# Four graph layers on eight cores: the last pair's hop by graph, its final sums in one task, gathered sums in PSUM

## The diff under test

The hop of pair 7 is summed, rounded and lowered for one graph and then the other, and each last product waits for its own graph alone. The two final sums become one VectorE task, whose steps alternate between the graphs, and one root serves both graphs. In every pair the gathered sum, scaled and added to y_out, is written back into its PSUM bank, and the rectifying step reads it there. Graph a is stored first. Paths for a bias in the bank are added too, and no pair uses them (`BIAS_IN_BANK = ()`).

```diff
 DVE_ORDER
-    sum_one:6 sum_out:5 invert_rows:7 stats_out:5 sum_one:7 bias_zero:6 moments_out:5 sum_out:6 stats_out:6 bias_zero:7
-    moments_out:6 sum_b:7 sum_a:7 make_b:7 make_a:7
+    sum_one:6 sum_out:5 invert_rows:7 stats_out:5 sum_one_a:7 sum_one_b:7 bias_zero:6 moments_out:5 sum_out:6 stats_out:6
+    bias_zero:7 moments_out:6 sum_last:7 make_a:7 make_b:7
 ACT_ORDER
-    round_hop:7 make_out:5 make_out:6
+    round_hop_a:7 round_hop_b:7 make_out:5 make_out:6
 POOL_ORDER
-    ... lower_hop:6 lower_hop:7 root_out:5 root_out:6 root_b:7 root_a:7
+    ... lower_hop:6 lower_hop_a:7 lower_hop_b:7 root_out:5 root_out:6 root_last:7
 SP_ORDER
-    store:2 store:3 store:4 store:5 store:6 store_b:7 store_a:7
+    store:2 store:3 store:4 store:5 store:6 store_a:7 store_b:7
...
+            def lower_hop_graph(b, task, rounded):
+                def go(t):
+                    pool.wait_ge(S[rounded], count(rounded, t.pair))
+                    pool.tensor_tensor(of(hop_lo, t)[:, b], of(hop_whole, t)[:, b], of(hop_hi, t)[:, b].bitcast(F32), ALU.subtract)\
+                        .then_inc(S[task], 1)
...
-            def root_graph(b, task, summed):
...
+            def root_last(t):
+                pool.wait_ge(S["sum_last"], count("sum_last", t.pair))
+                next_step(pool.tensor_tensor(variance_eps[:, N_OUT, t.pair], moments[:, N_OUT, t.pair, :, 1], eps_col[:], ALU.add))
+                pool.tensor_tensor(rstd[:, N_OUT, t.pair], variance_eps[:, N_OUT, t.pair], minus_half[:], ALU.pow).then_inc(S["root_last"], 1)
...
-            def zero_graph(b, task):
+            def zero_graph(b, task, lowered):
                 def go(t):
                     bank = take(t, task)[:, 0:F]
-                    pe.wait_ge(S["lower_hop"], t.done())
+                    pe.wait_ge(S[lowered], count(lowered, t.pair))
...
+            def round_hop_graph(b, task, summed):
+                def go(t):
+                    act.wait_ge(S[summed], count(summed, t.pair))
+                    if b == 0:
+                        free(act, "hop", t)
+                    act.activation(of(hop_hi, t)[:, b], of(hop_whole, t)[:, b], ACT.Copy).then_inc(S[task], 1)
...
+            def sum_one_graph(b, task, gathered):
+                def go(t):
+                    dve.wait_ge(S["invert_rows"], t.done())
+                    dve.wait_ge(S["copy_one"], t.done())
+                    hop = of(hop_whole, t)[:, b]
+                    dve.scalar_tensor_tensor(hop, bank_of(gathered, t)[:, 0:F], row_inv[:, t.pair, b:b + 1], hop, ALU.mult, ALU.add)\
+                        .then_inc(S[task], 1)
...
             def sum_out(t):
                 dve.wait_ge(S["gather_zero"], count("gather_zero", t.pair))
...
-                    last = dve.scalar_tensor_tensor(y, halves(bank_of("gather_zero", t))[:, b], row_inv[:, t.pair, b:b + 1], y, ALU.mult, ALU.add)
+                    last = dve.scalar_tensor_tensor(gathered, gathered, row_inv[:, t.pair, b:b + 1], of(y_out, t)[:, b], ALU.mult, ALU.add)
                 next_step(last)
-                dve.scalar_tensor_tensor(flat(of(y_out, t)), flat(of(y_out, t)), 0.0, flat(of(x3, t)), ALU.max, ALU.add).then_inc(S["sum_out"], 1)
+                dve.scalar_tensor_tensor(flat(of(y_out, t)), bank[:, :], 0.0, flat(of(x3, t)), ALU.max, ALU.add).then_inc(S["sum_out"], 1)
 
-            def sum_graph(b, task, product):
-                def go(t):
-                    dve.wait_ge(S[product], count(product, t.pair))
-                    dve.wait_ge(S["bias_zero"], t.done())
-                    y = of(y_out, t)[:, b]
-                    next_step(dve.scalar_tensor_tensor(y, bank_of(product, t)[:, 0:F], row_inv[:, t.pair, b:b + 1], y, ALU.mult, ALU.add))
-                    next_step(dve.scalar_tensor_tensor(y, y, 0.0, of(x3, t)[:, b], ALU.max, ALU.add))
-                    next_step(dve.bn_stats(stats[:, N_OUT, t.pair, b], y))
-                    dve.bn_aggr(moments[:, N_OUT, t.pair, b], stats[:, N_OUT, t.pair, b]).then_inc(S[task], 1)
+            def sum_last(t):
...
+                for b, product in enumerate(products):
+                    dve.wait_ge(S[product], count(product, t.pair))
+                    gathered = bank_of(product, t)[:, 0:F]
+                    summed[b] = step(dve.scalar_tensor_tensor(gathered, gathered, row_inv[:, t.pair, b:b + 1], of(y_out, t)[:, b], ALU.mult, ALU.add))
+                for b, product in enumerate(products):
+                    dve.wait_ge(dve_steps, summed[b])
+                    raised[b] = step(dve.scalar_tensor_tensor(of(y_out, t)[:, b], bank_of(product, t)[:, 0:F], 0.0, of(x3, t)[:, b], ALU.max, ALU.add))
+                for b in range(PAIR):
+                    dve.wait_ge(dve_steps, raised[b])
+                    taken[b] = step(dve.bn_stats(stats[:, N_OUT, t.pair, b], of(y_out, t)[:, b]))
+                for b in range(PAIR):
+                    dve.wait_ge(dve_steps, taken[b])
+                    last = dve.bn_aggr(moments[:, N_OUT, t.pair, b], stats[:, N_OUT, t.pair, b])
+                last.then_inc(S["sum_last"], 1)
...
-                make_a=make_graph(0, "make_a", "root_a"), make_b=make_graph(1, "make_b", "root_b"),
+                sum_last=sum_last, make_a=make_graph(0, "make_a", "root_last"), make_b=make_graph(1, "make_b", "root_last"),
```

More of the change, by code:

```diff
@@ L80 @@
     split_xw2:6 bias_scores:7 split_xw2:7 bias_zero:4 sum_out:4 bias_zero:5 stats_out:4 invert_rows:6 moments_out:4
-    sum_one:6 sum_out:5 invert_rows:7 stats_out:5 sum_one:7 bias_zero:6 moments_out:5 sum_out:6 stats_out:6 bias_zero:7
-    moments_out:6 sum_b:7 sum_a:7 make_b:7 make_a:7"""
+    sum_one:6 sum_out:5 invert_rows:7 stats_out:5 sum_one_a:7 sum_one_b:7 bias_zero:6 moments_out:5 sum_out:6 stats_out:6
+    bias_zero:7 moments_out:6 sum_last:7 make_a:7 make_b:7"""
 ACT_ORDER = """
@@ L109 @@
     make_out:3 round_edgesT:6 sum_edges:7 exp_edges:7 copy_one:6 round_edgesT:7 round_hop:6 copy_one:7 make_out:4
-    round_hop:7 make_out:5 make_out:6"""
+    round_hop_a:7 round_hop_b:7 make_out:5 make_out:6"""
 POOL_ORDER = """
@@ L125 @@
     weigh_edges:5 lower_edges:5 lower_hop:3 lower_hop:4 root_out:2 lower_hop:5 root_out:3 weigh_edges:6 lower_edges:6
-    weigh_edges:7 lower_edges:7 root_out:4 lower_hop:6 lower_hop:7 root_out:5 root_out:6 root_b:7 root_a:7"""
+    weigh_edges:7 lower_edges:7 root_out:4 lower_hop:6 lower_hop_a:7 lower_hop_b:7 root_out:5 root_out:6 root_last:7"""
 SP_ORDER = """
@@ L134 @@
     load_x:7 load_masks:7 load_adj_c:2 load_adj_c:3 load_adj_c:4 store:0 load_adj_c:5 load_adj_c:6 store:1 load_adj_c:7
-    store:2 store:3 store:4 store:5 store:6 store_b:7 store_a:7"""
+    store:2 store:3 store:4 store:5 store:6 store_a:7 store_b:7"""
 UNIT_SPLIT = """
@@ L173 @@
         "round_wa", "round_wb", "round_g", "round_wv", "round_w1", "round_wk", "round_two", "round_w2", "weigh_w2", "center_w2", "copy_scores",
-        "split_bias", "round_first_a", "round_first_b", "split_first_a", "split_first_b", "zero_a", "zero_b", "sum_a", "sum_b", "root_a",
-        "root_b", "make_a", "make_b", "store_a", "store_b", "load_wa", "load_wb", "load_g", "load_wv", "load_w1", "round_bias", "load_vectors", "load_b1", "load_b2", "load_ab", "load_w2", "load_wk", "load_two", "load_bias", "make_bias", "copy_bias")
+        "split_bias", "round_first_a", "round_first_b", "split_first_a", "split_first_b", "zero_a", "zero_b", "sum_last", "root_last",
+        "sum_one_a", "sum_one_b", "round_hop_a", "round_hop_b", "lower_hop_a", "lower_hop_b", "make_a", "make_b", "store_a", "store_b", "load_wa", "load_wb", "load_g", "load_wv", "load_w1", "round_bias", "load_vectors", "load_b1", "load_b2", "load_ab", "load_w2", "load_wk", "load_two", "load_bias", "make_bias", "copy_bias")
 GROUPED = ("spread", "gather_w", "mask_w", "max_w", "invert_w", "prob_w", "exp_w", "copy_w")
@@ L183 @@
     flip_x3="split_x3T", hop_two_a="split_xw2", hop_two_b="split_xw2", spread_scores="sum_edges", gather_one_a="sum_one", gather_one_b="sum_one",
-    hop_one="copy_one", hop_zero="bias_zero", gather_zero="sum_out", make_bias="copy_bias", zero_a="sum_a", zero_b="sum_b", make_g="split_g", make_mean="center_w2", make_scores="copy_scores")
+    hop_one="copy_one", hop_zero="bias_zero", gather_zero="sum_out", make_bias="copy_bias", zero_a="sum_last", zero_b="sum_last", make_g="split_g", make_mean="center_w2", make_scores="copy_scores")
 READERS = dict(
@@ L205 @@
 XW2_SLOTS = 3
+BIAS_IN_BANK = ()
 EPS_DEGREE = 1e-6
@@ L245 @@
     first_rounded=("round_first_a", "round_first_b"), first_split=("split_first_a", "split_first_b"),
-    last_product=("zero_a", "zero_b"), last_sum=("sum_a", "sum_b"), last_made=("make_a", "make_b"),
+    last_product=("zero_a", "zero_b"), last_summed=("sum_last", "sum_one_a", "sum_one_b"), last_hop_rounded=("round_hop_a", "round_hop_b"),
+    last_hop_lowered=("lower_hop_a", "lower_hop_b"), last_made=("make_a", "make_b"),
     statistics_taken=("stats_x1", "stats_x2", "stats_h", "stats_x3", "stats_out"),
```

(74 more changed lines are left out.)

## The program it belongs to

```python
def _L3_gnn_ref(X, A, Wv, bv, aw, ab, Wk, bk):
    Xw = X @ Wv + bv
    sj, si = Xw @ aw[:d, 0], Xw @ aw[d:, 0]
    e = leaky_relu(sj[:, None, :] + si[:, :, None] + ab[0], negative_slope=0.2)
    alpha_matrix = A * jnp.exp(e)
    transition = alpha_matrix / (jnp.sum(alpha_matrix, axis=-1, keepdims=True) + 1e-12)
    H = jnp.zeros(...)
    Xk = X
    for k in range(3):
        H = H + Xk @ Wk[k] + bk[k]
        Xk = jnp.einsum('bij,bjd->bid', transition, Xk)
    return relu(H)
...
x = _layernorm(x + _L3_gnn_ref(x, adj, ...), axis=-1)
```

## The kernel as it stood

| | before |
|---|---|
| median of three timed runs | 209.65 us |
| span of the profiled execution, slowest core | 206.6 us (cores 206.1 to 206.6) |
| TensorE matmul busy | 195.9 us, 95% |
| VectorE busy | 160.4 us, 78% |
| ScalarE busy | 146.4 us, 71% |
| GpSimd busy | 146.9 us, 71% |
| mean granted TensorE clock, dies 0 and 1 | 0.989, 0.987 |
| chain that ended last | PE 81%, DMA 5%, DVE 5%, SP queue 4%, POOL 2% |

### Its profile

One profiled execution on the slowest core, in us unless ns is written; L12 is line 12 of the kernel. 1 busy time (PEld: TensorE's weight loads), 2 busy tenths in 40 slices (PEclk: granted clock), 3 DMA queues, 4 the chain that ended last, 5 costly groups with the idle time before them and its releaser, 6 DMA issues.

```text
span 206.6 us, 4810 instructions; the slowest of 8 cores (206.1 to 206.6 us)
## 1 busy us (share of the span) xinstructions
PE 195.9 (95%) x1525; PEld 188.6 (91%) x1525; DVE 160.4 (78%) x527; ACT 146.4 (71%) x322; POOL 146.9 (71%) x260
## 2 busy tenths in 40 slices
PE   8899899999999999999999999999999999999940
PEld 8799899999999979999899889999999999999930
DVE  1654777686485799985999789986599995998993
ACT  5679889999983898756874874584539977757522
POOL 5396999999999988098684911287957594765783
PEclk9999999999999999999999999999999999999996
DMA  4899986567100000000000000001000023011004
GB/s 130 233 285 255 290 237 191 150 180 199 51 29 2 2 3 0 0 3 0 2 2 3 0 0 3 2 16 40 0 3 0 0 93 89 27 56 51 30 24 152
DMA packets 10261, 14.62 MB, mean 71 GB/s; under 512 B 1398, under 2 KB 5884, under 8 KB 10236
## 3 DMA queue, kind: packets, MB, share of 16 engines
q1 hardware_dynamic: 10236, 14.31, 23.7%
HBM read 12.21 MB, written 2.10 MB: 69 GB/s over the span
## 4 chain that ended last, share of the span: by engine, by line
PE 81%; DMA 5%; DVE 5%; SPq 4%; POOL 2%; issue 1%; POOLq 0%
PE bank L818 22%; PE bank L819 21%; PE bank L820 21%; DMA adj_in<-in_nodes_t 5%; PE bank L939 4%; PE bank L980 3%; PE bank L838 3%; PE bank L999 3%; SPq L614 2%; SPq L562 1%; PE bank L970 1%; PE bank L1049 1%; PE bank L848 1%; SPq L558 1%; POOL units_middle L766 1%
## 5 line engine op out<-in xcount | busy, mean ns | idle before, releaser
L818 PE MATMUL bank<-w_hi,units_split 128*128 128x256 f32 (+1 forms) x160 | 50.3, 314 | 1.6 <-DVE w_lo L1332 0.9
L819 PE MATMUL bank<-w_lo,units_split 128*128 128x256 f32 (+1 forms) x160 | 48.7, 305 | 0.0
L820 PE MATMUL bank<-w_hi,units_split 128*128 128x256 f32 (+1 forms) x160 | 48.7, 304 | 0.0
L818 PEld LDWEIGHTS bank<-w_hi,units_split 128*128 128x128 f32 x160 | 30.2, 189 | 3.0 <-DVE w_lo L1332 1.1
L820 PEld LDWEIGHTS bank<-w_hi,units_split 128*128 128x128 f32 x160 | 30.1, 188 | 1.4
L819 PEld LDWEIGHTS bank<-w_lo,units_split 128*128 128x128 f32 x160 | 30.2, 188 | 1.0
L742 POOL TENSOR_TENSOR rstd<-variance_eps,minus_half 128x2 f32<-128x2 f32 x39 | 27.3, 700 | 3.1
L1160 ACT ACTIVATE units_middle<-units_middle,offset,rstd 128x256 f32<-128x256 f32 x48 | 26.0, 592 | 4.3 <-POOL offset L745 4.1
L1370 DVE TENSOR_TENSOR units_split<-bank,units_split 128x512 fp32r<-128x512 f32 x32 | 21.5, 681 | 5.3 <-ACT units_split L1150 5.2
L1385 DVE BATCH_NORM_STATS2 stats<-units_middle 128x6 f32<-128x256 f32 x48 | 17.4, 410 | 4.1 <-POOL units_middle L766 4.1
L818 PE MATMUL bank<-wk_hi,units_split 128*128 128x256 f32 x64 | 18.4, 288 | 0.0
(11 more groups left out here) (180 smaller groups left out, 669.6 us busy)
## 6 DMA issues: line engine op xcount, KB each, us to landing
xT_in<-in_nodes_t SPq DMA_DIRECT2D x8, 256.0 KB, 8.2
x_in<-in_nodes SPq DMA_DIRECT2D x8, 256.0 KB, 3.5
out<-y_out SPq DMA_DIRECT2D x7, 256.0 KB, 2.0
adjT_in<-in_nodes_t SPq DMA_DIRECT2D x8, 128.0 KB, 7.0
adj_in<-in_nodes_t SPq DMA_DIRECT2D x8, 128.0 KB, 8.6
masks_in<-in_nodes SPq DMA_DIRECT2D x8, 128.0 KB, 5.6
adj_c<-in_nodes_t SPq DMA_DIRECT2D x8, 128.0 KB, 3.2
units_wide<-in_w SPq DMA_DIRECT2D x2, 512.0 KB, 4.4
```

The costliest lines, as they stand in the source:

```text
L818: pe.matmul(dst, rows[0], columns[0], start=start, stop=False)
L819: pe.matmul(dst, rows[0], columns[1], start=False, stop=False)
L820: return pe.matmul(dst, rows[1], columns[0], start=False, stop=stop)
```

## On the chip

About level: a run takes 0.43% less time than it did.

The changed kernel took 208.74 us, beside 209.83 us for the kernel before (medians of 22 runs each): ratio 0.9957, 95% interval [0.9941, 0.9973], so 0.43% or 0.90 us less, with 0.57 to 1.24 us inside the interval. The estimate lies above 0.3%, though the interval reaches down to 0.27%. The direction is the forecast one and the time is inside the forecast range, by 0.04 us at its lower end, but the size is not the forecast size.

What follows compares the result with a forecast made beforehand. TensorE was taken to bound the kernel until pair 7's last gathers, about 193.8 us, then VectorE to set the end. Terms -0.6 - 0.2 + 0.35 + 0.05 + 0.1 = -0.3 us gave 209.35 us, range 208.7 to 210.0.

Steps and rivals of the forecast that it cites:

- the last products were early already: Tail: last product started at 198.53 us, VectorE came at 199.74, already 0.9 us early; bringing it forward earns nothing by itself.
- The final sums: End of the tail: eight dependent VectorE instructions, 3.15 us, interleaved to an estimated 2.55 us: minus 0.6.
- The wide rectify step of pair 6: Rectify-and-add in the tail, 979 ns beside a GpSimd lowering, median 692; earlier lowering and PSUM source: minus 0.2 us.
- Given back: After the final sums: first normalization no longer hidden, about 0.35 us, and root of two columns, plus 0.05.
- The two stores leaving together: End of the kernel: both stores leaving together add 0.1 us.
- The way to a slower end: VectorE's PSUM writes cost 0.2 us more on each of four sums, plus twin stores queueing: 210.3 us.
- The second part of that way: End of the kernel: the twin stores queue behind each other for 0.3 us more.

Runs made afterwards that it cites:

- the one final task alone: Changed kernel with the hop of pair 7 whole and gathered sums in SBUF, keeping the interleaved final task; ratio to the kernel before 0.9979, tail 12.49 us.

## Looking back

### Why the prediction was right in direction and wrong in size

The main cause of the gain is the interleaving of the two final sums, the last VectorE work of the kernel: for each graph of the last pair a scale-and-add, a rectify step, statistics and moments. From the first row sum of the last pair on, VectorE sets the path for 9.1 us; only GpSimd's root, the last normalization and its store follow. In those 9.1 us two chains of four steps, each step waiting for the one before, became four pairs whose members overlap, and 3.14 us became 2.38 us. With the steps put back in turn the sums took 3.11 us, the tail (from that row sum to the end) grew from 12.19 to 13.02 us, beside 12.89 before the change, and the mean span of all cores over 10 runs was 206.34 us, beside 206.35 for the kernel before. The tail as a whole lost 0.70 us in the change. The measured 0.90 us (0.57 to 1.24) agrees with that within its interval; the cause of the remaining 0.2 us, if it is real, is not known.

The forecast of 209.35 us, 0.3 us less, had the sign right. That the time, 208.74 us, fell inside the range of 208.7 to 210.0 us is in part luck: it did so by 0.04 us, and beside the experiments the kernel before itself took 208.84 us. The outcome held most likely, no difference over 0.3% (chance 0.61), is not the measured one; the one that came, faster by over 0.3%, had 0.25.

Point by point:

- That VectorE and not TensorE bounds the end, and that the last products were early already: right. With the hop of the last pair (its middle features, rounded and lowered ahead of the last product) whole again instead of graph by graph, the last normalization ended at 9.80 us of the tail, against 9.79.
- The final sums, forecast at minus 0.6 us: this is the term most mis-sized; it measured minus 0.76. The forecast took each pair at nearly the full length of its two bars, with 0.13 us off for all overlap from pair to pair. But the chain shows 0.77, 0.65, 0.66 and 0.23 us for the four pairs. What a wait costs is in the traces: a rectify step of 256 columns took 0.46 us of the path when the next step waited for it, and 0.33 us when another graph's step came between. The Trainium skill, "VectorE: DVE Perf Modes", section "The DRAIN you can't avoid", holds that a semaphore after each step costs nothing extra beside steps without one. No run here shows that comparison, for in the final sums of all the kernels each scale-and-add, rectify and statistics step signals a semaphore; what the change took away is the wait for the step just before.
- The wide rectify step of pair 6, forecast at minus 0.2 us because GpSimd's lowering would end earlier and one source leaves SBUF: it measured minus 0.29, 0.98 to 0.69, and 0.31 with the gap behind it. Both reasons are real, and each suffices alone: 0.69 us with the sums in SBUF but the hop by graph, 0.69 us with the hop whole but the sums in PSUM, 0.97 us with neither. The traces fit an exclusion. With both inputs in SBUF, the step began 0.42 us before the lowering's end and took 0.28 us more than its usual 0.69, and a small GpSimd instruction begun behind it lasted until just after its end (0.64 and 0.68 us where it otherwise takes 0.2). With one input in PSUM, step and lowering overlapped by 0.41 us and neither was longer. The Trainium skill, "SBUF — State Buffer", section "Who interferes with whom", states that a VectorE instruction with two SBUF inputs contends with a GpSimd instruction that reads SBUF; the traces agree for the lowerings and small sums, with these numbers, and show one meeting that cost nothing, told in the last section.
- Given back, because both normalizations now wait for one root, forecast at 0.35 + 0.05 us: right. From the end of the final sums to the end of the last normalization it was 1.43 us before and 1.80 after, 0.37 more.
- The two stores leaving together, forecast at plus 0.1 us: nothing seen. From the last normalization to the end of the span it is 2.40 us in both kernels, and 2.37 to 2.49 in the four experiments, whose stores leave together too.
- The way to a slower end, VectorE writing into PSUM at a higher price: it fell. The final sums take 2.38 us with the sums in PSUM and 2.39 with them in SBUF.
- The second part of that way, the twin stores queueing for 0.3 us: it fell too, by the same 2.40 us.

So the forecast -0.3 us became -0.70 in the tail, a difference of 0.40: 0.16 from the sums, 0.11 from the wide step with the small gap beside it, 0.10 from the stores and 0.03 from the root and normalizations. Four small terms, each off to the cautious side, turned a gain of 0.33% in the tail into "no difference that matters".

Whether a part of the gain comes from pairs before the last is settled by the trace: the 119.7 us ahead of the tail stayed within 0.2 us, although the one wide step there that had been long, 0.92 to 0.96 us, took 0.69 us too. The chain of waits runs through TensorE there.

### What to carry to other kernels

Where one engine alone sets the end, list its steps and ask of each whether the next waits for it: pairing two independent chains of four short VectorE steps saved 0.09 us per step here, where half-width pieces on engines that were early anyway saved nothing once the long step was free. When a GpSimd and a VectorE instruction both read SBUF and one of them is long there, either take one VectorE input from PSUM or move the GpSimd instruction out of its way; doing both added nothing here. A merged task gives back what it delays: a normalization that was hidden before is paid in full (0.37 us of 1.07 gained).

### What the runs showed of the hardware that was not expected

Writing into PSUM cost a VectorE step no more than writing into SBUF: two scale-and-adds of 256 columns, which read one input from PSUM in either case, took 0.85 us into PSUM and 0.84 into SBUF. Reading one input from PSUM in place of SBUF cost nothing either: the wide step took 691 against 692 ns when undisturbed.

The exclusion between VectorE and GpSimd was seen beside lowerings of 1.3 us and GpSimd's small sums, but not for a root that was already running: with the sums in SBUF, its 0.69 us power was followed 0.17 us later by two rectify steps from SBUF, and both took their usual 0.69 and 0.75 us. In the other order the power was held up. In the kernel before, core 4, it began 0.03 us after a rectify step from SBUF and took 0.94 us:

```profile
200.26 0.42 DVE L1566 SCALAR_TENSOR_TENSOR y_out<-y_out,units_middle 128x256 f32<-128x256 f32 x1
...
200.29 0.94 POOL L742 TENSOR_TENSOR rstd<-variance_eps,minus_half 128x2 f32<-128x2 f32 x1
```

So for the power it mattered which of the two began first, while a lowering that was already running did hold the wide step up. Why a running power holds nothing up was not tried.

A run's time followed its slowest core: in the runs of the changed kernel it was that core's span and 1.75 to 1.84 us. The cores differed by 2.1 us in the first 75 us of the profiled execution of the changed kernel, and by 2.4 us in that of the one final task alone. That is more than twice the gain, and it is why the tail, measured from a mark late in the kernel, and the mean span over all cores and runs told the variants apart where their totals could not.
